# A decoder layer's cross attention rewritten as a stream of equal slots

## The chip, the cores and the metric

One Trainium2 chip, one of its cores. Times are device microseconds of one execution of the whole program; the time given for a kernel is the median of its runs. The engines are TensorE (PE, with its weight loads PEld), VectorE (DVE), ScalarE (ACT), GpSimd (POOL) and SyncE (SP, which only issues transfers here).

## What is computed

A decoder layer on x of shape [16, 256, 512] in float32: differential self attention, then cross attention to a context of [16, 256, 512], then a mixture of eight experts with a shared expert. The change touches the middle stage, which is, per batch element:

```python
x = x + _L0_xattn_ref(_layernorm(x, axis=-1), ctx_2048, ctx_2048)
# inside, with b=16, h=8 heads, d=256, m=n=512, c=256:
qh = q.reshape(b * h, d // h, m); kh = k.reshape(b * h, d // h, -1); vh = v.reshape(b * h, c // h, -1)
qk = jnp.einsum('bdm,bdn->bmn', qh, kh) * scale
sm = jax.nn.softmax(qk, axis=-1)
ret = jnp.einsum('bmn,bcn->bcm', sm, vh)
```

So a head has 32 rows of the sequence as its inner dimension, and its score matrix is 512 by 512. The rows that leave the stage are normalised again, transposed, and multiplied with the router's weights (the logits), because the next stage routes rows to experts.

## The kernel before

Three functions run one after the other: `differential_attention`, `cross_attention`, `mlp`. Each writes out an in-order program for every engine, with semaphores between them; there is no planner. `cross_attention` goes over the 16 batch elements, one step for each.

**The work of one batch element.** TensorE computes the scores twice. Scores by query (`scores_by_query`, L1512): 32 products of 96 by 128 by 512, each into one bank of PSUM (`m_ps`), from which VectorE takes the row maximum (`maxima`, L1382). The 32 maxima are negated, transposed by TensorE (`turn_max`), copied by ScalarE and placed by two small transfers of SyncE into two extra rows of the stacked queries (`place_max`, L1059). Scores by key (`scores_by_key`, L1557): 32 products of 98 by 128 by 512 with the maximum already subtracted, into one of two banks (`e_ps`), from which ScalarE takes the exponential (L1298) into `probs`. Four of these make a quad; there are eight quads for an element. For each quad, TensorE then adds the weighted values (`sum_values`, L1571) and the sums of the probabilities (`sum_probs`, L1579), four products each.

The operands are stacked in three parts (high, low, high) so that the products keep float32 accuracy: ScalarE makes the high parts (`query_hi_part`, `context_hi_part`), GpSimd the low parts (`lo_parts`), and SyncE issues 24 transfers of 128 KB, twelve for the queries and twelve for the keys (`stack`, L1051), into one of three slots of `q_st` and `k_st`.

**After the sums.** ScalarE copies both sums out (`weighted_values`, L1243 and L1244), VectorE inverts the sums in two halves of 256 columns (`invert`, L1399), GpSimd multiplies and adds the residual (`residual`, L1176 and L1178), VectorE takes the statistics (L1355), GpSimd the deviation, ScalarE normalises (`normalise_x2`, L1271), TensorE transposes (`turn_x2`), ScalarE and VectorE split the result into a high and a low part (`split_hi_part`, `split_lo_part`), TensorE computes the logits and turns them. The transposes, the turned maxima and the logits share two banks (`t_ps`).

**The order of the work.** Step b does the quads of element b, the scores by query and the maxima of element b+1, the rows after the sums of element b-1, and the loading, splitting and stacking of element b+2. In step b the scores by query are dealt out over the eight quads by a table, and on TensorE one quad q looks so:

```python
BEATS = [3, 4, 5, 5, 4, 4, 7, 0]
# if q == 3: turn_x2; 5: logits; 6: turn_logits; 7: context_turned(b + 2), turn_max(b + 1)
for j in range(4):
    # one score by query of b + 1 while any is left, then one score by key of quad q + 1 of b
sum_values(q)
# the scores by query that are left
sum_probs(q)
```

At q = 7 there is no score by query and no next quad, so the first quad of element b+1 starts in the next step, behind a wait for the placed maxima (`nm_placed`). A prologue prepares elements 0 and 1 and computes all scores by query of element 0 alone; an epilogue finishes element 15.

ScalarE's queue also issues transfers that belong to the next stage: each expert's weights are rearranged from `weights` to `w_exp` in DRAM by 44 pieces of two transfers each (`arrange_piece`, L125 with runs of at most 512 bytes, eight for each of 128 rows, and L127 with rows of 2 KB), three pieces in a step, at quads 0, 3 and 6; eight fills (`fill_piece`); and in steps 0 to 5 one clearing transfer of 3.3 MB (`clear_rows`, L1275). At its end ScalarE waits for all of them (`prepared`).

Of the kernel before, what the change touches and what calls it, by code (L numbers as in the profile page):

```python
# [28 lines left out]
F32 = mybir.dt.float32  # L29
# [109 lines left out]
PREPARED = 16 * (2 * len(expert_pieces()) + E + SLOTS_IN)  # L139
# [789 lines left out]
def cross_attention(nc, x1, context, router, ident, x2, x3, xt, logits_out, weights, w_exp, x_sorted, prepared):  # L929

    M_ITEMS, E_ITEMS, QUAD_ITEMS = 32, 32, 8
    PSLOTS = 4
    BEATS = [3, 4, 5, 5, 4, 4, 7, 0]
    with ExitStack() as ctx:
# [30 lines left out]
        mx = sb("mx", [P, XHEADS * XC], F32)  # L965
# [13 lines left out]
        t_ps = [ps(f"t{i}") for i in range(2)]  # L979
        m_ps = [ps(f"m{i}") for i in range(2)]  # L980
# [3 lines left out]
        consts, fills, gw_step = sem("consts"), sem("fills"), sem("gw_step")  # L984
# [7 lines left out]
        t_full = [sem(f"t_full{i}") for i in range(2)]  # L992
        t_free = [sem(f"t_free{i}") for i in range(2)]
        m_full = [sem(f"m_full{i}") for i in range(2)]
        m_free = [sem(f"m_free{i}") for i in range(2)]
# [12 lines left out]
        def steps(eng, prologue, step, epilogue):  # L1008

            T = Ring(2)
            prologue(T)
            for b in range(B):
                step(T, b, b % 3, b // 3, older=b >= 2, prev=b >= 1, nxt=b + 1 < B, after=b + 2 < B)
            epilogue(T)

        def later(slot, use, n):

            return (slot + n) % 3, use + (slot + n) // 3
# [4 lines left out]
        def _(sp):  # L1026
            sp.dma_start(idf[:], ident).then_inc(consts, 16)
            sp.dma_start(flat(gw_raw[:]), router).then_inc(consts, 16)
# [3 lines left out]
            def load(n):  # L1032
# [4 lines left out]
                sp.wait_ge(lo_ready, n * 2 + 2)  # L1037
# [3 lines left out]
            def stack(n, slot, which):  # L1041


                st, hi, lo, order = ((q_st, qh, ql, (0, 1, 0)), (k_st, kh, kl, (0, 0, 1)))[which]
                if which == 0:
                    sp.wait_ge(st_used, n + 1)
                    sp.sem_inc(passed, 1)
                sp.wait_ge(lo_ready, n * 2 + which + 3)
# [4 lines left out]

            def place_max(T, slot):

                s, u = T.take()
                sp.wait_ge(t_free[s], u + 2)
                for pt in range(2):
                    sp.dma_start(q_st[96 + pt:97 + pt, slot, :, :].bitcast(F32),  # L1059
# [6 lines left out]

            def store_xt(T, n):
                for _ in range(2):
                    s, u = T.take()
                    sp.wait_ge(t_free[s], u + 2)  # L1070
                    sp.sem_inc(passed, 1)
                sp.dma_start(rows(xt[0], n), flat(tr_hi[:]).bitcast(F32)).then_inc(xt_stored, 16)
                sp.dma_start(rows(xt[1], n), flat(tr_lo[:]).bitcast(F32)).then_inc(xt_stored, 16)
                T.skip(1)
# [6 lines left out]
            def store_logits(T, n):  # L1081
                s, u = T.take()
                sp.wait_ge(t_free[s], u + 2)
# [3 lines left out]
            def prologue(T):  # L1087
                load(0)
                stack(0, 0, 0)
                stack(0, 0, 1)  # L1090
                for _ in range(2):
                    s, u = T.take()
                    sp.wait_ge(t_free[s], u + 2)
                load(1)
                stack(1, 1, 0)
                stack(1, 1, 1)
                T.skip(2)
                place_max(T, 0)

            def step(T, b, slot, use, older=True, prev=True, nxt=True, after=True):  # L1100
                if after:
                    load(b + 2)
                if prev:
                    store_x2(b - 1)
                for t in range(NT):
                    sp.dma_start(x1r_sb[:, t, :], rows(x1, b * NT + t)).then_inc(x1r_loaded, 16)
                if after:
                    stack(b + 2, (slot + 2) % 3, 0)
                if prev:
                    store_x3(b - 1)  # L1110
                    store_xt(T, b - 1)
                if after:
                    stack(b + 2, (slot + 2) % 3, 1)
                if prev:
                    store_logits(T, b - 1)
                if after:
                    T.skip(2)
                if nxt:
                    place_max(T, (slot + 1) % 3)

            def epilogue(T):
                store_x2(B - 1)
                store_x3(B - 1)
                store_xt(T, B - 1)
                store_logits(T, B - 1)
                sp.wait_ge(x2_stored, B * 32 + 1)
                sp.wait_ge(xt_stored, B * 32 + 1)
                sp.wait_ge(lg_stored, B * 16 + 1)
                sp.wait_ge(x3_stored, B * 32 + 1)

            steps(sp, prologue, step, epilogue)

        @block.gpsimd
        def _(pool):
# [26 lines left out]
            def lo_parts(n):  # L1161

                pool.wait_ge(hi_ready, n * 2 + 1)
                g.tensor_tensor(flat(ql[:]), flat(xn[:]), flat(qh[:]).bitcast(F32), ALU.subtract).then_inc(lo_ready, 1)
# [1191 lines left out]
```

## Time and profile before

| what | value |
|---|---|
| runs of before | 3438.89, 3455.82, 3457.29 us; median 3455.82 |
| the profiled execution, its own time | 3445.72 us |
| its span, first to last instruction | 3443.6 us |
| self attention, up to the cross attention's first instruction | 1294.5 us |
| cross attention, from there to the next stage's first transfer | 1294.5 to 2162.7, so 868.2 us |
| experts | 2162.7 to the end, 1280.9 us |
| busy in the whole span | PE 3127.0 (91%), DVE 2074.9 (60%), ACT 1652.5 (48%), POOL 681.5 (20%) |
| granted TensorE clock, mean | 0.960 |

The stages don't overlap: each begins when every engine has finished the one before. A share of the whole span is therefore a mean over three stages with different limits, and the cross attention is read from stretches of its own. A matmul's end is modelled, and matmuls overlap, so a busy TensorE can still be waiting at every second instruction; the distance from one start to the next says more. Issuing a transfer is not counted as busy on ScalarE.

### The profile page before, as it was taken

The numbers are of one execution on the slowest core, as the hardware profiler recorded it, in microseconds if no ns is written. First come the engines' busy times: TensorE is split into PE (matmuls) and PEld (weight loads), VectorE is DVE, ScalarE is ACT, GpSimd is POOL, SyncE is SP. The second block draws the span as 40 slices with busy tenths as digits, with TensorE's granted clock in tenths as the row PEclk, the third lists the DMA queues.
The fourth block names the chain that finished last, engine by engine and source line by source line (L and its number), as shares of the span: only waits on it lengthen the run. The fifth ranks groups of instructions, "written<-read, shape, count | busy, mean of one in ns | idle before, by whom it ended". The sixth has DMA issues, their size and how long they took to land. (4 is left out here: it accounts for less than half of the span.)

```text
span 3443.6 us, 54208 instructions
## 1 busy us (share of the span) xinstructions
PE 3127.0 (91%) x20386; PEld 2148.2 (62%) x20386; DVE 2074.9 (60%) x3376; ACT 1652.5 (48%) x2781; POOL 681.5 (20%) x767
## 2 busy tenths in 40 slices
PE   4999999999999983888888887699999999999999
PEld 3666666666666641333333332588899999988887
DVE  3776776776777643666666664444566666555544
ACT  2455555555555541455555554333466666533332
POOL 1222222222222202222222211163000000011100
PEclk8999999999999995899999999899999999999999
DMA  4334434433433404777765551687366666676642
GB/s 108 61 74 83 79 68 85 80 68 76 83 75 71 79 26 121 228 226 230 198 181 167 149 155 64 228 318 248 145 240 241 246 238 248 232 257 208 213 154 74
DMA packets 288280, 527.06 MB, mean 153 GB/s; under 512 B 70408, under 2 KB 154120, under 8 KB 282904
## 3 DMA queue, kind: packets, MB, share of 16 engines
q1 hardware_dynamic: 217672, 356.46, 38.2%
q0 software_dynamic: 18416, 128.86, 10.2%
q10 hardware_dynamic: 51936, 38.28, 3.6%
q8 instruction: 167, 2.74, 0.3%
q14 instruction: 89, 0.73, 0.1%
HBM read 294.82 MB, written 130.55 MB: 124 GB/s over the span
## 5 line engine op out<-in xcount | busy, mean ns | idle before, releaser
L552 ACT ACTIVATE d_probs<-d_e 128x512 f32<-128x512 f32 x768 | 417.3, 596 | 422.4 <-PE d_e L825 280.0
L673 DVE TENSOR_REDUCE d_mx<-d_m 128x2 f32<-128x512 f32 (+1 forms) x768 | 493.3, 684 | 163.0 <-PE d_m L858 162.0
L2026 DVE TENSOR_TENSOR f_w_lo<-f_raw,f_w_hi 128x1536 fp32r<-128x1536 f32 (+1 forms) x205 | 350.0, 1707 | 271.2 <-ACT f_w_hi L1972 271.1
L1382 DVE TENSOR_REDUCE c_mx<-c_m 128x1 f32<-128x512 f32 x512 | 329.0, 679 | 191.4 <-PE c_m L1512 191.3
L1298 ACT ACTIVATE c_probs<-c_e 128x512 f32<-128x512 f32 x512 | 289.7, 599 | 212.0 <-PE c_e L1557 196.1
L2219 PE MATMUL f_bank<-f_xh,f_w_hi 128*128 128x512 f32 (+2 forms) x1640 | 341.5, 330 | 22.6 <-DVE f_w_lo L2026 20.3
L1972 ACT CAST f_w_hi<-f_raw 128x1536 fp32r<-128x1536 f32 (+1 forms) x205 | 295.6, 1442 | 125.1 <-PE f_bank L2237 111.4
L2219 PE MATMUL f_bank<-f_xh,f_w_lo 128*128 128x512 f32 (+2 forms) x1640 | 338.7, 329 | 0.0
L2219 PE MATMUL f_bank<-f_xl,f_w_hi 128*128 128x512 f32 (+2 forms) x1640 | 338.3, 328 | 0.0
L2219 PEld LDWEIGHTS f_bank<-f_xh,f_w_hi 128*128 128x128 f32 (+1 forms) x1640 | 263.1, 184 | 56.8 <-issue 23.0
L1512 PE MATMUL c_m<-c_k_st,c_q_st 96*128 96x512 f32 x512 | 251.3, 497 | 28.7 <-DVE c_mx L1382 20.7
L2219 PEld LDWEIGHTS f_bank<-f_xh,f_w_lo 128*128 128x128 f32 (+1 forms) x1640 | 259.1, 185 | 27.7
L2219 PEld LDWEIGHTS f_bank<-f_xl,f_w_hi 128*128 128x128 f32 (+1 forms) x1640 | 259.0, 185 | 27.7
L1557 PE MATMUL c_e<-c_q_st,c_k_st 98*128 98x512 f32 x512 | 222.7, 448 | 55.6 <-ACT c_probs L1298 28.9
L2001 ACT CAST f_h_hi<-f_h 128x512 fp32r<-128x512 f32 (+2 forms) x205 | 102.3, 499 | 332.7 <-DVE f_h L2175 332.7
L2237 PE MATMUL f_bank<-f_w_hi,f_h_hi 128*128 128x512 f32 (+1 forms) x586 | 229.5, 392 | 1.5 <-DVE f_acc L2049 1.5
L2237 PE MATMUL f_bank<-f_w_lo,f_h_hi 128*128 128x512 f32 (+1 forms) x586 | 229.2, 391 | 0.0
L2237 PE MATMUL f_bank<-f_w_hi,f_h_lo 128*128 128x512 f32 (+1 forms) x586 | 228.2, 389 | 0.0
L1512 PEld LDWEIGHTS c_m<-c_k_st,c_q_st 96*128 96x128 f32 x512 | 101.8, 199 | 197.9 <-DVE c_mx L1382 134.6
L811 PE MATMUL d_e<-d_q_st,d_k_st 50*128 50x512 f32 x768 | 193.8, 499 | 32.1 <-ACT d_probs L552 30.1
L847 PE MATMUL d_m<-d_k_st,d_q_st 48*128 48x128 f32 (+1 forms) x2048 | 203.0, 296 | 11.1 <-DVE d_mx L673 7.7
L877 PE MATMUL d_o<-d_probs,d_v_sb 128*32 128x512 f32 x1536 | 210.2, 621 | 0.0
(195 smaller groups left out, 4894.2 us busy)
## 6 DMA issues: line engine op xcount, KB each, us to landing
f_raw<-weights_in SPq DMA_DIRECT2D x88, 768.0 KB, 5.3
d_q_st<-d_q_tr SPq DMA_DIRECT2D x128, 256.0 KB, 5.6
x_sorted_scratch<-c_zrow ACTq DMA_DIRECT2D x6, 3328.0 KB, 11.2
f_rows_in<-x_sorted_scratch SPq DMA_DIRECT2D x78, 256.0 KB, 3.1
y_sorted_scratch<-f_acc SPq DMA_DIRECT2D x78, 256.0 KB, 2.4
d_x_sb<-x_in SPq DMA_DIRECT2D x64, 256.0 KB, 4.6
d_q_st<-d_q_tr SPq DMA_DIRECT2D x128, 128.0 KB, 5.3
c_q_st<-c_qh SPq DMA_DIRECT2D x128, 128.0 KB, 3.4
```

The lines of the kernel that those rows point to most:

```text
L552: a.activation(probs[:, g % PSLOTS, gi, :], e_ps[e % 2][:], ACT.Exp, scale=HD ** -0.5).then_inc(e_free[e % 2], 1)
L673: v.tensor_reduce(mx[:, h % 2, br, first:first + count, t], m_ps[slot][:].rearrange("p (a k) -> p a k", a=count), AX_X, ALU.max).then_inc( ...
L847: mm(m_ps[banks_[br][0]][:, a * n:a * n + n], q_st[lo:hi, s, first + a, t * P:t * P + P], k_st[lo:hi, par, half * HALF_G + gi, 0:n], start ...
L877: ins = mm(o_ps[to:to + 32, :], v_sb[:, h // 2 % SLOTS, kt, h % 2 * HALF_G + 2 * gp + g2, :], probs[:, g % PSLOTS, 2 * g2 + br, :], start= ...
L1298: a.activation(probs[:, ps_, j, :], e_ps[s][:], ACT.Exp, scale=XROWS ** -0.5).then_inc(e_free[s], 1)
L1382: v.tensor_reduce(mx[:, i:i + 1], m_ps[s][:], AX_X, ALU.max).then_inc(m_free[s], 1)
L1512: mm(m_ps[s][:], q_st[0:96, slot, h, c * P:c * P + P], k_st[0:96, slot, h, :], start=True, stop=True).then_inc(m_full[s], 1)
L1557: mm(e_ps[s][:], k_st[0:98, slot, 4 * t + j, c * P:c * P + P], q_st[0:98, slot, 4 * t + j, :], start=True, stop=True).then_inc(e_full[s], 1)
L1972: a.copy(w_of(w_hi, u), raw_of(u)).then_inc(w_hi_done, 1)
L2026: v.tensor_tensor(w_of(w_lo, u), raw_of(u), w_of(w_hi, u).bitcast(F32), ALU.subtract).then_inc(w_lo_done, 1)
L2219: ins = mm(dst, w[:, col:col + u.width], x[:, at % 2, c, 0:u.tokens], start=(m == 0), stop=(m == len(parts) - 1))
L2237: ins = mm(y_of(u.kind, u.n, t)[:], part[0:u.width, s, t * P:t * P + P], w[0:u.width, at:at + D], start=(u.first and m == 0), stop=(u.last ...
```

## The change

Every engine now runs the same loop over slots, eight to a batch element, with a fixed assignment of every piece of work to a slot of some step. There is no prologue or epilogue of another form: three steps ahead of element 0 and two after element 15 run the same code with the parts left out that have no element.

- Scores by query: four in every slot, alternating with the four scores by key of the next quad, across the border of a step too. They run three slots ahead of the step: slots 5 to 7 of step b take the first twelve of element b+2, slots 0 to 4 of the next step its other twenty. `m_ps` has three banks in place of two, `mx` two buffers.
- One bank in place of two for all transposes, turned maxima and logits (`t_ps`).
- On TensorE the order within a slot is the eight scores, the turned maxima (slot 5), both sums of the quad, then the slot's other transposes or logits.
- ScalarE takes two exponentials of a quad, then the slot's copies out of PSUM, then the other two, then the rest.
- The rows after the sums spread over two further steps (the transposed rows and the logits of element n come in steps n+1 and n+2); the inversion is done in quarters of 128 columns.
- Loading starts one element earlier; SyncE stacks keys before queries; GpSimd makes the context's low part before the queries'.
- The 44 pieces and 8 fills are issued by GpSimd (pieces in slots 0, 2 and 5), which at its end waits for them; the six clearing transfers stay on ScalarE.

The core of the diff:

```diff
-    M_ITEMS, E_ITEMS, QUAD_ITEMS = 32, 32, 8
-    PSLOTS = 4
-    BEATS = [3, 4, 5, 5, 4, 4, 7, 0]
+    M_ITEMS, QS, BEAT, EARLY = 32, 8, 4, 3
+    M_BANKS = 3
+    PSLOTS, AHEAD = 4, 3
...
-        t_ps = [ps(f"t{i}") for i in range(2)]
-        m_ps = [ps(f"m{i}") for i in range(2)]
+        t_ps = ps("t")
+        m_ps = [ps(f"m{i}") for i in range(M_BANKS)]
...
+        def steps(step):
+            for b in range(-AHEAD, B + 2):
+                for q in range(QS):
+                    step(b, q)
+        def quad_after(b, q):
+            g = QS * b + q + 1
+            return g if 0 <= g < QS * B else None
+        def scores_in(b, q):
+            n, first = (b + 1, BEAT * (q + EARLY)) if q < QS - EARLY else (b + 2, BEAT * (q - QS + EARLY))
+            return [(n, i) for i in range(first, first + BEAT)] if live(n) else []
...
         def _(sp):
+            load_rows(0)
+            load_context(0)
+            def step(b, q):
+                if q == 0 and live(b + 2):
+                    stack(b + 2, 1)
+                    stack(b + 2, 0)
+                if q == 1 and live(b - 2):
+                    store_xt(b - 2)
+                if q == 2 and b >= -2 and live(b + 3):
+                    load_context(b + 3)
+                if q == 4 and live(b - 2):
+                    store_logits(b - 2)
+                if q == 4 and live(b - 1):
+                    store_x2(b - 1)
+                if q == 4 and live(b):
+                    load_residual(b)
+                if q == 5 and live(b + 1):
+                    place_max(b + 1)
+                if q == 6 and live(b - 1):
+                    store_x3(b - 1)
+                if q == 7 and live(b + 4):
+                    load_rows(b + 4)
...
         def _(pool):
+            def step(b, q):
+                if q == 1 and live(b - 1):
+                    residual(b - 1, 0)
+                if q == 3 and live(b - 1):
+                    residual(b - 1, 1)
+                if q == 3 and live(b + 3):
+                    reciprocal_deviation(0, b + 3)
+                if q == 4 and live(b - 1):
+                    reciprocal_deviation(1, b - 1)
+                if live(b) and q in (0, 2, 5):
+                    arrange_piece(pool, 3 * b + (0, 2, 5).index(q), weights, w_exp, prepared)
+                if q == 3 and B - E <= b < B:
+                    fill_piece(pool, b - B + E, weights, w_exp, prepared)
+                if q == 6 and live(b + 3):
+                    context_lo_part(b + 3)
+                if q == 7 and live(b + 3):
+                    query_lo_part(b + 3)
+            pool.wait_ge(prepared, PREPARED)
...
         def _(act):
             def context_hi_part(n):
+                if n:
+                    act.wait_ge(stacked[(n - 1) % 3], (n - 1) // 3 * 384 + 384)
...
+            def step(b, q):
+                g = quad_after(b, q)
+                if g is not None:
+                    exponentials(g, (0, 1))
+                if q == 0 and live(b - 1):
+                    weighted_values(b - 1, 1)
+                if q == 4 and live(b):
+                    weighted_values(b, 0)
+                if q in (1, 2) and live(b + 2):
+                    context_out(b + 2, q - 1)
+                if q == 0 and live(b - 2):
+                    split_hi_part(b - 2, 1)
+                if q == 7 and live(b - 1):
+                    split_hi_part(b - 1, 0)
+                if q == 3 and live(b - 2):
+                    logits_out(b - 2)
+                if q == 4 and live(b - 2):
+                    turned_logits_out(b - 2)
+                if g is not None:
+                    exponentials(g, (2, 3))
+                if q == 2 and 0 <= b < SLOTS_IN:
+                    clear_rows(b)
+                if q == 5 and live(b + 1):
+                    max_out(b + 1)
+                if q == 5 and live(b - 1):
+                    normalise_x2(b - 1)
+                if q == 5 and live(b + 3):
+                    context_hi_part(b + 3)
+                if q == 7 and live(b + 3):
+                    query_hi_part(b + 3)
...
         def _(dve):
+            def step(b, q):
+                scores = scores_in(b, q)
+                maxima(scores[:2])
+                if q == 5 and live(b + 1):
+                    negate(b + 1)
+                if q == 0 and live(b - 1):
+                    invert(b - 1, 1, (0,))
+                if q == 0 and live(b - 2):
+                    split_lo_part(b - 2, 1)
+                if q == 1 and live(b - 1):
+                    invert(b - 1, 1, (1, 2))
+                if q == 2 and live(b - 1):
+                    invert(b - 1, 1, (3,))
+                if q == 3 and live(b + 3):
+                    x1_statistics(b + 3)
+                if q == 4 and live(b - 1):
+                    x2_statistics(b - 1)
+                if q in (5, 6) and live(b):
+                    invert(b, 0, ((0, 1), (2, 3))[q - 5])
+                if q == 7 and live(b - 1):
+                    split_lo_part(b - 1, 0)
+                if q == 7 and live(b + 3):
+                    x1_normalise(b + 3)
+                maxima(scores[2:])
...
         def _(pe):
+            def step(b, q):
+                g, scores = quad_after(b, q), scores_in(b, q)
+                for j in range(4):
+                    if scores:
+                        score_by_query(*scores[j])
+                    if g is not None:
+                        score_by_key(g, j)
+                if q == 5 and live(b + 1):
+                    turn_max(b + 1)
+                if live(b):
+                    sum_values(QS * b + q)
+                    sum_probs(QS * b + q)
+                if q in (0, 1) and live(b + 2):
+                    context_turned(b + 2, q)
+                if q == 2 and live(b - 2):
+                    logits(b - 2)
+                if q == 3 and live(b - 2):
+                    turn_logits(b - 2)
+                if q in (6, 7) and live(b - 1):
+                    turn_x2(b - 1, q - 6)
```

The first score by query of an element waits on TensorE for all 24 stacking transfers of its slot; the first score by key waits for the placed maxima.

## Rows read from the trace of the kernel before

**Rows 1.** Busy time by stretch, four stages; columns: stretch, engines' busy us, PEclk, DMA share, GB/s.
```profile
1294.50:1371.10 76.60, 27.04 (x51) 12.99 (x51) 26.48 (x47) 6.43 (x11) 22.71 (x14) 0.50 0.48 116
1371.10:2103.00 731.90, 632.53 (x3260) 260.29 (x3259) 479.52 (x737) 390.19 (x696) 171.92 (x170) 0.94 0.65 185
2103.00:2162.70 59.70, 37.41 (x195) 14.57 (x194) 14.94 (x18) 25.71 (x48) 10.48 (x14) 0.79 0.22 82
2162.70:3443.60 1280.90, 1251.71 (x6992) 1094.76 (x6992) 696.13 (x834) 563.56 (x773) 189.89 (x209) 0.99 0.62 220
```

**Rows 2.** The same view, two of the fifteen steps (PE, PEld, DVE, ACT, POOL busy).
```profile
1616.00:1664.00 48.00, 41.17 (x220) 17.26 (x219) 32.42 (x51) 26.44 (x47) 12.10 (x12) 0.96 0.82 243
...
1859.00:1910.00 51.00, 44.50 (x220) 17.95 (x219) 32.86 (x51) 26.69 (x48) 12.10 (x12) 0.90 0.60 161
```

**Rows 3.** Timeline, all engines, one quad of the step that starts at 1616.
```profile
1623.24 0.50 PE L1512 MATMUL c_m<-c_k_st,c_q_st 96*128 96x512 f32 x1
...
1624.08 2.42 ACT L1298 ACTIVATE c_probs<-c_e 128x512 f32<-128x512 f32 x4 [2.48 <-PE c_e L1557]
...
1625.80 1.06 PE L1571 MATMUL c_o<-c_probs,c_vt 128*32 128x512 f32 x8
...
1627.65 0.50 PE L1512 MATMUL c_m<-c_k_st,c_q_st 96*128 96x512 f32 x1
```

**Rows 4.** Timeline, TensorE alone, around the turn of that step and later in it.
```profile
1610.76 1.09 PE L1495 MATMUL c_t<-c_idf,c_ctx_sb 128*128 128x128 f32 x8
...
1615.69 0.73 PE L1557 MATMUL c_e<-c_q_st,c_k_st 98*128 98x512 f32 x2 [1.30 <-DMA c_q_st<-c_nm_t]
...
1634.65 1.09 PE L1495 MATMUL c_t<-c_idf,c_x3n 128*128 128x128 f32 x8 [1.47 <-ACT c_x3n L1271]
...
1646.46 0.74 PE L1532 MATMUL c_t<-c_tr_hi,c_gw 128*128 128x256 f32 x4
```

**Rows 5.** Who waited for whom, 1371 to 2163; columns: total us, times, longest us.
```profile
ACT c_probs L1298 <- PE c_e L1557: 196.1, 124, 5.3
DVE c_mx L1382 <- PE c_m L1512: 185.6, 123, 7.0
...
PEld c_m L1512 <- DVE c_mx L1382: 119.1, 225, 1.6
```

**Rows 6.** Groups by line, 1371 to 2163: the reciprocals.
```profile
L1399 DVE RECIPROCAL c_l_sb<-c_l_sb 128x256 f32<-128x256 f32 x64 | 111.3, 1742 | 77.4 <-ACT c_l_sb L1244 77.4
```

**Rows 7.** Single lines, issue time in ns min/median/max: table transfers, and GpSimd's own.
```profile
L125 ACTq DMA_DIRECT2D w_exp_scratch<-weights_in x40: 497/587/624, 1376.4 to 2010.3; - x40
...
L127 ACTq DMA_DIRECT2D w_exp_scratch<-weights_in x40: 615/819/2449, 1377.1 to 2011.0; - x40
...
L1923 POOL DMA_DIRECT2D f_rows_in<-x_scratch x32: 546/582/814, 2163.6 to 2357.2; - x32
```

**Rows 8.** Stacking: us from issue to landing (the last figure), and SyncE's timeline.
```profile
c_k_st<-c_kh SPq DMA_DIRECT2D x128, 128.0 KB, 3.8
...
1601.12 6.68 SPq L1051 DMA_DIRECT2D c_k_st<-c_kh  x8
1607.85 2.58 SPq L1051 DMA_DIRECT2D c_k_st<-c_kl  x4
...
1635.32 5.68 SPq L1051 DMA_DIRECT2D c_q_st<-c_qh  x4
...
1643.87 2.53 SPq L1051 DMA_DIRECT2D c_q_st<-c_qh  x4
```

**Rows 9.** Timeline at the head of the cross attention.
```profile
1330.10 2.52 SPq L1051 DMA_DIRECT2D c_k_st<-c_kl  x4
...
1370.20 1.22 PE L1557 MATMUL c_e<-c_q_st,c_k_st 98*128 98x512 f32 x2 [3.15 <-DMA c_q_st<-c_nm_t]
```

**Rows 10.** Timeline at its tail, and the next stage's first transfer.
```profile
2140.86 1.04 PE L1579 MATMUL c_l<-c_probs,c_ones 128*32 128x512 f32 x8
...
2162.73 0.39 SPq L1842 DMA_DIRECT2D f_acc<-logits_scratch  x1
```

More of the change, by code:

```diff
@@ L1006, in cross_attention, with live, turns_in, uses @@
         passed = sem("passed")
[L1008 to L1021, printed above, removed]
+        def steps(step):
+            for b in range(-AHEAD, B + 2):
+                for q in range(QS):
+                    step(b, q)
+        def live(n):
+            return 0 <= n < B
+        def quad_after(b, q):
[4 more added lines that the diff above has]
+            return [(n, i) for i in range(first, first + BEAT)] if live(n) else []
+        def turns_in(b, q):
+            n, name = {0: (b + 2, ("context", 0)), 1: (b + 2, ("context", 1)), 2: (b - 2, ("logits", 0)),
+                       3: (b - 2, ("turned", 0)), 5: (b + 1, ("max", 0)), 6: (b - 1, ("rows", 0)),
+                       7: (b - 1, ("rows", 1))}.get(q, (-1, None))
+            return [(n, *name)] if live(n) else []
+        def uses():
+            t, m = [], []
+            def step(b, q):
+                m.extend(scores_in(b, q))
+                t.extend(turns_in(b, q))
+            steps(step)
+            return {**{at: (n % M_BANKS, n // M_BANKS) for n, at in enumerate(m)},
+                    **{(name, batch, k): n for n, (batch, name, k) in enumerate(t)}}
+        PLACE = uses()
         block = ctx.enter_context(nc.Block())
@@ L1121, in epilogue, with load_residual @@
[L1121 to L1131, printed above, removed]
+            def load_residual(n):
+                for t in range(NT):
+                    sp.dma_start(x1r_sb[:, t, :], rows(x1, n * NT + t)).then_inc(x1r_loaded, 16)
@@ L1133, in _ @@
+            steps(step)
+            sp.wait_ge(x2_stored, B * 32 + 1)
+            sp.wait_ge(xt_stored, B * 32 + 1)
+            sp.wait_ge(lg_stored, B * 16 + 1)
+            sp.wait_ge(x3_stored, B * 32 + 1)
         @block.gpsimd
@@ L1180, in prologue @@
-            def prologue(T):
-                for n in range(2):
-                    reciprocal_deviation(0, n)
-                    lo_parts(n)
-            def step(T, b, slot, use, older=True, prev=True, nxt=True, after=True):
-                if prev:
-                    residual(b - 1)
-                if after:
-                    reciprocal_deviation(0, b + 2)
-                if prev:
-                    reciprocal_deviation(1, b - 1)
-                if after:
-                    lo_parts(b + 2)
@@ L1201, in _ @@
+            steps(step)
+            pool.wait_ge(prepared, PREPARED)
         @block.scalar
@@ L1203, in _ @@
             a = nc.scalar
-            act.wait_ge(consts, 32)
+            act.wait_ge(set_up, 32)
             act.wait_ge(fills, 6)
@@ L1341, in _ @@
+            steps(step)
+            act.wait_ge(set_up, 32 + 16 * SLOTS_IN)
         @block.vector
@@ L1477, in _ @@
+            steps(step)
         @block.tensor
@@ L1516, in turn_max, with sum_probs @@
+            def sum_probs(g):
+                n, q = divmod(g, QS)
+                t, c = divmod(q, XC)
+                if c == 0 and n * NT + t:
+                    pe.wait_ge(sums_out, (n * NT + t) * 2)
+                for j in range(4):
+                    ins = mm(l_ps[32 * j:32 * j + 32, :], ones[:], probs[:, g % PSLOTS, j, :],
+                             start=(c == 0), stop=(c == XC - 1))
+                ins.then_inc(p_free[g % PSLOTS], 1)
+            def turn_max(n):
                 pe.wait_ge(nm_ready, n + 1)
-                transposes(T, [nm[:]])
@@ new lines, in turn_logits, with step @@
+            def turn_logits(n):
+                pe.wait_ge(t_free, PLACE["logits", n, 0] + 2)
+                pe.sem_inc(passed, 1)
+                transposes(("turned", n, 0), [lg_t[:, t * P:t * P + P] for t in range(NT)])
+            def step(b, q):
+                g, scores = quad_after(b, q), scores_in(b, q)
+                for j in range(4):
+                    if scores:
[15 more added lines that the diff above has]
+                    turn_x2(b - 1, q - 6)
@@ L1629 @@
+            steps(step)
 class Unit:
```

483 lines of the change are left out of this document (136 added, 347 removed).

## The prediction

> **What bounds the kernel now.** I read the stretches first. The three stages don't overlap, so only the cross attention can change [rows 1]: a head of 76.6 us up to the first exponential, fifteen steps that take 731.9 us from one element's first exponential to the next one's (48.8 us each), and the last step with its tail, 59.7 us. The profiled execution took 3445.7 us, 2.1 us more than its span and 10.1 us less than the median of the runs; the sum below is made against it.
>
> Then the steps one by one. None of the engines is full [rows 2]: in 48 us VectorE is busy 32.4, ScalarE 26.4, GpSimd 12.1, and the 16 DMA engines 0.82 of the time in a step that also clears rows, 0.60 in a later one. TensorE shows 41.2, but its matmuls overlap, so I look at starts. Where a quad runs undisturbed, four scores by query, four by key and sixteen products of the sums take 4.41 us from start to start, and ScalarE works 2.42 of it [rows 3]. Eight such quads are 35.3 us. The step takes 48.8, so some 13 us go elsewhere.
>
> The timeline shows where [rows 4]: TensorE does transposes while no exponentials run, waits 1.30 us for the placed maxima before a step's first score by key, and waits 1.47 us for the normalised rows with every later score queued behind that wait. The waits agree [rows 5]: ScalarE waits 196.1 us in all for scores by key and VectorE 185.6 us for scores by query, while TensorE's weight loads wait 119.1 us for VectorE to free one of the two score banks. Both followers wait for TensorE and TensorE waits for them in turn: it is the order of work that bounds the steps, no engine.
>
> At the places where TensorE pauses the clock also falls: a step of 51 us has a granted clock of 0.90, one of 48 us 0.96 [rows 2], where 1.00 is 2.4 GHz.
>
> **The change part by part, for one steady step.**
>
> The equal slots: 8 x 4.41 = 35.3 us [rows 3]. The order of eight alternating scores and then the sums is that of the undisturbed quad, and it now goes on across the border of a step.
>
> TensorE's other work runs with nothing beside it on TensorE, so it is added whole: eight transposes of the context 1.09 us, eight of the rows 1.09, the logits two groups of 0.74, together 1.5, and the three small turns (maxima, logits) at an eighth of 1.09 each, 0.4 [rows 4]. Sum 4.1 us. ScalarE's exponentials of the next slot are late by as much, so VectorE and ScalarE gain room there and lose nothing.
>
> The third score bank: the 119.1 us of rows 5 are 7.9 us in a step, but most lies inside quads whose length the exponentials set. With three banks the third score of a slot need not wait for the first maximum. I cost it at nothing; it could give 0.1 us a slot, 0.8 a step, which goes into the low end.
>
> The single transpose bank: each use must now be emptied before the next. The uses stand in different slots, 4.41 us or more apart, and each is emptied by one or two copies, so slots hide it. If VectorE's copy of the low part is late, TensorE waits with the next slot's scores behind it. I allow 0.5 us a step for slots 0 and 7, where that copy is behind an inversion or the split of the same slot, and 0.5 more for slot 5, where ScalarE has the normalisation and the context's high part on top of four exponentials. These 1.0 us are an estimate between nothing and 3 us, the two waits of rows 4 staying as they are.
>
> The inversion in quarters: four of 1742 ns become eight [rows 6]. Each costs between a half, 871 ns, and the whole; I take 0.95 us because most of the time must go with the columns, so VectorE has 33.0 us of work in place of 32.4. It fits in 40 us.
>
> The wait for the placed maxima: they are now turned in slot 5 and needed in slot 7. The transfer, whose wait was 1.30 us [rows 4], has a slot and a half as cover. What is late next, if that cover goes, is the first quad's exponentials, one for one.
>
> Table transfers leave ScalarE: 3 x (0.587 + 0.819) = 4.2 us of its queue in a step [rows 7], exponentials standing behind them. ScalarE has room, and its new waits are those above, so this is worth nothing by itself here; it is part of why ScalarE keeps up. On GpSimd no row of before shows this shape. Its plain transfer of 128 rows costs 0.582 us [rows 7]. A piece has 8 x 128 short runs and up to 128 longer ones: 1.1 us if the count doesn't matter (two issues at the minimum of 0.546), 5.2 us if 1152 runs cost in proportion. I take 1.6, nearer the single row there is. Three are 4.8 us and GpSimd comes to 17 of 40 us; at 5.2 each it comes to 28. Behind them in its queue stand the residual, the deviations and the low parts, for which SyncE's stacking waits; each has slots to spare at either end, so I cost it at nothing. The Trainium skill, page "DMA: Bandwidth & Descriptors", section "Issuing engines are not separate DMA queues", says that transfers started by any engine run on the same 16 DMA engines and that another issuer saves only the time to issue. By that rule the move frees these 4.2 us of ScalarE and not one byte of traffic; the first rival stands on the DMA share itself.
>
> SyncE's stacking is what comes nearest. Its 24 issues took 11.1 us for the queries and 9.3 for the keys in a step with clearing, and a transfer lands 3.8 us after its issue [rows 8]: 24.2 us in all. They start about when slot 0 starts and are needed at slot 5, which is 5 x 4.41 + 3 for the transposes, logits and turns on the way, 25 us later. That is just enough. In the six steps with clearing I add 2 us each, 12 us.
>
> So a steady step is 35.3 + 4.1 + 1.0 = 40.4 us; fifteen are 606, with the 12 for stacking 618. At the beginning the clock stands at 0.50, that is 1.2 GHz [rows 1], and some two slots of the first step run at about twice their length; I add 5. That makes 623 in place of 731.9: 109 us less.
>
> Head: the last stacking issue of element 0 began by 1330.1 and the first score by key stood at 1370.2 [rows 9], 32 maxima later. The same 24 transfers, the same 32 maxima and the same placing remain, with twelve scores of element 1's before it that mostly fit into waits. I take 0, bounds -3 and +4. Tail: from the last sums at 2140.9 to the next stage at 2162.7 [rows 10] there is one chain through all engines; one transpose bank and more reciprocals lengthen it by some 2 us, and the last step, without scores by query, loses about as much in waits. I take 0, bounds -4 and +4.
>
> The sum: 3445.7 - 109 = 3337 for an execution like the profiled one; a median like before's would be 3347. I predict 3340.
>
> **The rivals.**
>
> *The transfers bound the steps.* In a step with clearing the DMA engines are busy 0.82 x 48 = 39.4 us [rows 2]; in 40.4 us they would have to be at 0.97. If they don't get above 0.82, the six steps stay at 48 and 6 x 5.6 = 34 us are lost: 3374. For it: SyncE's issues already stretch there, 5.68 us for four [rows 8]. Against: a busy share grows with waiting, and the other nine steps have 0.60.
>
> *VectorE becomes the bound.* 33.0 us of work, and its queue now waits in order for ScalarE's copies and for the first score of each slot. At 1.2 us a slot the step is 42.6: 15 x 2.2 = 33 us lost, 3373. For it: it is the fullest follower. Against: three banks let TensorE run ahead.
>
> *The waits only change place.* At 1 us more in each slot, 8 in a step, the step is again 48.8 and the time 3446. This would be a change that doesn't do what it says. Against it stands that in rows 5 both followers wait for TensorE.
>
> *GpSimd's queue sets the pace, and the kernel is slower.* Its place is the pieces in slots 0, 2 and 5 ahead of the low parts; a late low part delays the stacking, and that the scores. It decides where 12.1 us and three pieces exceed 48.8, at 12.2 us a piece, over twice the proportional price. At 15 us the step is 57.1 and the time 15 x 8.3 = 125 us above before, 3571. The Trainium skill, page "SBUF — State Buffer", section "SBUF: two separate sides", says that GpSimd can't write descriptors while VectorE runs an operation that takes the port they share. In rows 7 the longest such issue is 814 ns against a median of 582, which by itself is far from that point.
>
> **How the numbers follow.** Forecast 0.55, transfers 0.2, VectorE 0.15, no gain 0.05, GpSimd 0.05. Low end: no stall, no stacking loss and the banks' 0.8 us in half of the steps, 15 x 39.0 + 5 = 590, so 142 us less, 3304, and a little less for the spread of runs: 3300. High end: both middle rivals in part, 3395. A difference of 0.5%, 17 us, is about what a measurement of this kernel can tell from no change. Faster by more than that: 0.9; within it 0.05; slower 0.05.
>
> **What would show it.** Right: steps of 40 to 43 us with a granted clock near 1.00; VectorE near 80% busy in them; TensorE's waits for the score banks nearly gone; issue of a piece on GpSimd 1 to 5 us; first score by key near 1370; the experts unchanged at 1281. Wrong: the first score by query of an element waiting for stacking in every step; VectorE without idle time; ScalarE waiting as long for scores by key as before; GpSimd busy through the step.

## The result and the profile after

The changed kernel takes 3308.05 us (median of 4 runs, 3305.04 to 3310.59) beside 3453.94 for the kernel before (4 runs): a ratio of 0.9579, 95% interval 0.9562 to 0.9595. The profiled execution took 3307.93 us, span 3306.1. Line numbers in a view are those of the kernel that the view is of.

By stretch (stretch, busy us of PE, PEld, DVE, ACT, POOL, PEclk, DMA share, GB/s): fifteen steps from one element's first exponential to the next one's, the last step with the tail, the experts.

```profile
1366.70:1966.30 599.60, 562.07 (x3221) 257.91 (x3220) 457.77 (x779) 361.23 (x689) 230.55 (x254) 0.96 0.75 223
1966.30:2025.30 59.00, 38.44 (x225) 15.99 (x224) 17.10 (x26) 27.61 (x54) 11.07 (x16) 0.84 0.27 101
2025.30:3306.00 1280.70, 1251.52 (x6992) 1094.52 (x6992) 696.21 (x834) 563.45 (x773) 188.63 (x209) 0.99 0.63 220
```

Beside [rows 1], the steps went from 731.9 to 599.6 us, 132.3 less; the first exponential comes 4.4 us earlier (1366.7 for 1371.1); the last stretch is 0.7 shorter; the experts are as before. That is all of the 137.5 us between the two spans. (Between the medians it is 146, since before's profiled execution lay 8 us under its median of these runs.)

But the steps are not all alike. By the distance between first exponentials, the six that clear rows take 42.2, 43.9, 44.1, 44.3, 44.3 and 44.9 us; of the nine after them seven take 37.5 or 37.6 and the last two 37.2 and 35.7. The same view for one of each kind:

```profile
1497.00:1541.00 44.00, 39.11 (x219) 18.09 (x218) 31.50 (x55) 24.77 (x47) 16.52 (x18) 0.92 0.82 261
...
1780.70:1818.20 37.50, 36.65 (x221) 16.95 (x220) 31.43 (x55) 24.43 (x47) 17.17 (x19) 1.00 0.76 218
```

The work in the two is nearly the same; what differs is the granted clock, and a wait shown below. Against [rows 2], TensorE's granted clock in the late step is 1.00, which is 2.4 GHz, throughout, and VectorE is busy for 84% of it.

Who waited for whom, 1370 to 2030 (total us, times, longest us):

```profile
ACT c_probs L1282 <- PE c_e L1470: 235.8, 166, 7.9
...
DVE c_mx L1373 <- PE c_m L1460: 107.5, 83, 6.8
PEld c_e L1470 <- ACT c_probs L1282: 94.5, 248, 2.5
...
PE c_m L1460 <- DMA c_q_st<-c_qh: 24.9, 6, 6.1
```

Both followers still wait for TensorE, as in [rows 5], ScalarE even longer than the 196.1 us of before. Of the other direction one half is gone: the 119.1 us that TensorE's weight loads waited for VectorE's maxima are 1.1 us now, the last figure of this group by line (1366.7 to 1998). The other half, weight loads that wait for ScalarE to free a bank, stays (94.5 us).

```profile
L1460 PEld LDWEIGHTS c_m<-c_k_st,c_q_st 96*128 96x128 f32 x470 | 92.9, 198 | 70.5 <-DMA c_q_st<-c_qh 30.4 <-issue 27.1 <-DVE c_mx L1373 1.1
```

The same line has a new releaser in first place: the stacked queries, 30.4 us. TensorE's matmuls in a late step show how little of all this is left between slots (timeline; a bracket is idle time before the group):

```profile
1695.38 0.50 PE L1460 MATMUL c_m<-c_k_st,c_q_st 96*128 96x512 f32 x1
...
1697.69 0.30 PE L1443 MATMUL c_t<-c_idf,c_nm 128*128 128x128 f32 x1
...
1699.78 0.50 PE L1460 MATMUL c_m<-c_k_st,c_q_st 96*128 96x512 f32 x1
...
1701.58 0.50 PE L1470 MATMUL c_e<-c_q_st,c_k_st 98*128 98x512 f32 x1 [0.36 <-ACT c_probs L1282]
...
1704.35 0.66 PE L1443 MATMUL c_t<-c_idf,c_x3n 128*128 128x128 f32 x4
1704.76 0.48 PE L1460 MATMUL c_m<-c_k_st,c_q_st 96*128 96x512 f32 x1
...
1709.40 0.48 PE L1460 MATMUL c_m<-c_k_st,c_q_st 96*128 96x512 f32 x1
...
1713.94 0.63 PE L1443 MATMUL c_t<-c_idf,c_ctx_sb 128*128 128x128 f32 x4 [0.19 <-DVE c_tr_lo L1396]
1714.32 0.48 PE L1460 MATMUL c_m<-c_k_st,c_q_st 96*128 96x512 f32 x1
```

Slots 5, 6, 7 and 0 start at 1695.38, 1699.78, 1704.76 and 1709.40 and the next at 1714.32: 4.40, 4.98, 4.64 and 4.92 us. The two waits, 0.36 and 0.19 us, are the only ones of the matmuls in these four slots.

In a step that clears rows, SyncE's queue and TensorE look so (two timelines; ScalarE issued the clearing transfer at 1512.87):

```profile
1501.11 5.22 SPq L1082 DMA_DIRECT2D c_k_st<-c_kh  x8
1506.37 3.07 SPq L1082 DMA_DIRECT2D c_k_st<-c_kl  x4
1509.49 2.61 SPq L1082 DMA_DIRECT2D c_q_st<-c_qh  x4
1512.14 3.97 SPq L1082 DMA_DIRECT2D c_q_st<-c_ql  x4
1516.16 8.38 SPq L1082 DMA_DIRECT2D c_q_st<-c_qh  x4
...
1528.81 0.80 PE L1460 MATMUL c_m<-c_k_st,c_q_st 96*128 96x512 f32 x1 [4.40 <-DMA c_q_st<-c_qh]
```

In a late step, which clears nothing, the last two groups of four take 2.5 us each:

```profile
1796.69 2.53 SPq L1082 DMA_DIRECT2D c_q_st<-c_ql  x4
1799.26 2.52 SPq L1082 DMA_DIRECT2D c_q_st<-c_qh  x4
```

So from the first stacking issue to the start of slot 5's scores it took 1528.81 - 1501.11 = 27.7 us, where TensorE had been there after 23.3. Such a wait stands in each of the six steps, 24.9 us together (the last line of the waits above). The granted clock is 0.50 from 1528.4 to 1535.2, and slot 5 takes 6.2 to 6.6 us in these steps for 4.7. The six steps take 38.7 us more than six late ones, 6.5 on average (4.7 to 7.4).

### The profile page after: what moved, and what is told of

Same layout as the page of the kernel before. It is cut to its first block and busy times, and to the rows that moved or that the text cites. A ratio compares the mean times of both kernels' runs of the same rounds, so it can differ in the third digit from the quotient of the medians.

```text
span 3306.1 us, 54476 instructions
## 1 busy us (share of the span) xinstructions
PE 3057.9 (92%) x20386; PEld 2150.6 (65%) x20386; DVE 2061.3 (62%) x3440; ACT 1627.2 (49%) x2781; POOL 743.8 (22%) x855
## 3 DMA queue, kind: packets, MB, share of 16 engines
q1 hardware_dynamic: 217672, 356.46, 39.3%
## 5 line engine op out<-in xcount | busy, mean ns | idle before, releaser
L1373 DVE TENSOR_REDUCE c_mx<-c_m 128x1 f32<-128x512 f32 x512 | 321.0, 675 | 130.8 <-PE c_m L1460 130.2
L1282 ACT ACTIVATE c_probs<-c_e 128x512 f32<-128x512 f32 x512 | 282.7, 607 | 239.7 <-PE c_e L1470 239.3
L2139 PEld LDWEIGHTS f_bank<-f_xh,f_w_lo 128*128 128x128 f32 (+1 forms) x1640 | 259.0, 185 | 27.7
L2139 PEld LDWEIGHTS f_bank<-f_xl,f_w_hi 128*128 128x128 f32 (+1 forms) x1640 | 258.8, 185 | 27.7
L1460 PE MATMUL c_m<-c_k_st,c_q_st 96*128 96x512 f32 x512 | 228.2, 456 | 50.0 <-DMA c_q_st<-c_qh 47.2
L1918 ACT ACTIVATE f_act_g<-f_bank 128x512 f32<-128x512 f32 (+2 forms) x205 | 98.1, 479 | 205.7 <-PE f_bank L2139 205.7
```

Source lines behind the costliest of these rows:

```text
L1282: a.activation(probs[:, g % PSLOTS, j, :], e_ps[e % 2][:], ACT.Exp, scale=XROWS ** -0.5).then_inc(e_free[e % 2], 1)
L1373: v.tensor_reduce(mx[:, n % 2, i:i + 1], m_ps[s][:], AX_X, ALU.max).then_inc(m_free[s], 1)
L1460: mm(m_ps[s][:], q_st[0:96, n % 3, h, c * P:c * P + P], k_st[0:96, n % 3, h, :], start=True, stop=True).then_inc(m_full[s], 1)
L2139: ins = mm(dst, w[:, col:col + u.width], x[:, at % 2, c, 0:u.tokens], start=(m == 0), stop=(m == len(parts) - 1))
```

## The experiments

The kernel before was run again beside these: its medians there were 3448.0 us (7 runs) and, for the last three, 3452.66 (19 runs). The ratios are to these, so differences of a few microseconds between kernels are read from their steps.

Theory: the gain is the closed gaps of TensorE, and the changed kernel loses some 6.5 us in each clearing step because the clearing transfer stands against the last stacking transfers. Rivals: the DMA engines are full in those steps, so the loss moves with the bytes; or what helped was the issues taken from ScalarE, or the third bank.

**Clearing later in the step**, behind the context's high part.

```diff
-                if q == 2 and 0 <= b < SLOTS_IN:
-                    clear_rows(b)
...
+                if q == 5 and 0 <= b < SLOTS_IN:
+                    clear_rows(b)
```

> The changed kernel with the six clearing transfers issued in slot 5, behind the context's high part, in place of slot 2. Theory: in steps 0 to 5 the last stacking transfers land late because the clearing transfer, issued in slot 2, shares the DMA engines with them; in slot 5 it finds them landed. Those steps fall from 44.3 us to 38 to 40 and the time to 3270 to 3285. Rival 1, the DMA engines are simply full in a step that also clears: the steps stay at 44, the time near 3308. Rival 2, it is the early steps' low clock: no change either.

3275.59 us, ratio 0.9502 (0.9487 to 0.9518). The six steps take 37.2 to 38.5 us. Nearly the same bytes go in these steps, and the DMA share of two of them (from one element's first exponential to the next one's) is well above the 0.82 of [rows 2] and of the changed kernel's step:

```profile
1444.40:1482.80 38.40, 37.01 (x221) 17.03 (x220) 31.60 (x54) 24.48 (x48) 16.51 (x18) 1.00 0.96 287
1482.80:1521.30 38.50, 36.95 (x221) 17.00 (x220) 31.72 (x54) 24.47 (x48) 16.48 (x18) 1.00 0.98 302
```

So the engines were not full at 0.82. It was the order in which the transfers met: TensorE's matmuls waited 24.9 us for the stacked queries in the changed kernel and wait 0.8 here. What is left against the next run, 5.6 us in the six steps, goes with waits of TensorE, up to 1.5 us, for the placed maxima, whose transfers now follow the clearing.

**Clearing in steps 14 and 15**, which stack nothing.

```diff
-                if q == 2 and 0 <= b < SLOTS_IN:
-                    clear_rows(b)
+                if q in (1, 3, 6) and b >= B - 2 and b < B:
+                    clear_rows(3 * (b - B + 2) + (1, 3, 6).index(q))
```

> The changed kernel with the six clearing transfers issued in steps 14 and 15, three in each, when stacking is over. Theory: steps 1 to 5 become like steps 6 to 12, 37.6 us, step 0 about 39 with its low clock, and the last two steps and the tail stay within 3 us: 3265 to 3275. Rival, full DMA engines: the same gain in the early steps, but the last two steps are longer by several us each, 3280 or more. Rival, low clock alone: the early steps stay above 42 and the time near 3308.

3269.91 us, ratio 0.9487 (0.9471 to 0.9503). The early steps take 35.8 to 37.8 us. Of the two that now clear, step 14 takes 36.4 us for 35.7, and step 15 with the tail 59.0 as before. The stretch that held the clearing has nearly the full clock (the changed kernel's stretch of 1367 to 1630 has 0.91):

```profile
1367.00:1630.00 263.00, 257.18 (x1508) 117.50 (x1508) 215.66 (x370) 169.01 (x321) 108.14 (x118) 0.99 0.75 208
```

The clearing's place cost 38 us between the medians, 40 between the spans, and this version has the lowest median of all that were run.

**The same in the kernel before:** clearing in its steps 14 and 15.

```diff
-                    if q == 2 and b < SLOTS_IN:
-                        clear_rows(b)
+                    if q in (1, 3, 6) and b >= B - 2:
+                        clear_rows(3 * (b - B + 2) + (1, 3, 6).index(q))
```

> The kernel before with its clearing moved from the first six steps to the last two, as in the run of the new kernel that gained 38 us. Theory: before, a step of 48 us has time for the stacking even beside the clearing, so the collision is one that the new kernel's shorter steps brought about: 3440 to 3450 us, within 8 us of before. Rival: the collision was in the kernel before already and cost about the same there: 3410 to 3420.

3447.01 us, ratio 0.9986 (0.9974 to 0.9999): at most 0.3%. In the two profiled executions the first six steps take 287.0 us for 293.3, and the fifteenth 50.2 for 46.6. Steps of 48 us had time for the stacking beside the clearing: in neither execution does TensorE wait for stacked operands. The collision became costly only when the steps shrank.

**Pieces and fills back on ScalarE** in the changed kernel, at the same slots, behind the slot's last two exponentials; the final wait for them goes with them.

```diff
-                if live(b) and q in (0, 2, 5):
-                    arrange_piece(pool, 3 * b + (0, 2, 5).index(q), weights, w_exp, prepared)
-                if q == 3 and B - E <= b < B:
-                    fill_piece(pool, b - B + E, weights, w_exp, prepared)
...
+                if live(b) and q in (0, 2, 5):
+                    arrange_piece(act, 3 * b + (0, 2, 5).index(q), weights, w_exp, prepared)
+                if q == 3 and B - E <= b < B:
+                    fill_piece(act, b - B + E, weights, w_exp, prepared)
```

> The changed kernel with the 44 pieces and 8 fills issued by ScalarE again, in the same slots, behind the slot's four exponentials. Theory (the stream of slots brings the gain, and ScalarE has room): at most 1 us a step, 3308 to 3325. Rival (the move of the table transfers brings a large part): three pieces of 1.4 us or more stand ahead of exponentials in every step, 4.2 us x 15 = 63 us, 3371 or more.

3314.52 us, ratio 0.961 (0.9594 to 0.9626), against 0.9579 (0.9562 to 0.9595): the intervals just touch, so the times alone hardly show a difference; the spans differ by 7.1 us and the late steps by more than they vary. Late steps take 38.3 to 40.0 us in place of 37.5. The loss is in slot 5, up to 5.6 us for 4.7, where ScalarE also normalises and makes the context's high part; slots 0 and 2 lose nothing. In every other late step the clock falls too:

```profile
1665.10:1703.50 38.40, 36.62 (x221) 16.96 (x220) 31.48 (x55) 24.57 (x48) 12.18 (x12) 1.00 0.78 221
1703.50:1743.50 40.00, 38.20 (x221) 17.23 (x219) 31.48 (x55) 24.68 (x47) 12.18 (x12) 0.96 0.76 209
```

The six clearing steps lose nothing more (39.3 to 45.0): TensorE still waits for the stacked queries there, 20.2 us together.

**The move to GpSimd alone, in the kernel before:** one piece at the start of GpSimd's step, two and the fill behind its low parts.

```diff
-                    if q in (0, 3, 6):
-                        arrange_piece(act, 3 * b + q // 3, weights, w_exp, prepared)
...
+                arrange_piece(pool, 3 * b, weights, w_exp, prepared)
...
+                arrange_piece(pool, 3 * b + 1, weights, w_exp, prepared)
+                arrange_piece(pool, 3 * b + 2, weights, w_exp, prepared)
```

> The kernel before with one part of the change: its table transfers are issued by GpSimd (one piece at the step's start, two and the fill behind the low parts of its quads), the order of the work as before. Theory: before, ScalarE waits 196.1 us for scores by key, so its queue has room and 4.2 us a step off it are mostly absorbed; GpSimd has about as much idle time. 3430 to 3450 us against some 3448, and ScalarE's waits for scores by key grow. Rival: the issues stand on the path, four of them in each step, and 4.2 us a step come back: 15 x 4.2 = 63 us less, about 3385.

3450.28 us, ratio 0.9997 (0.9987 to 1.0006). The expected growth of ScalarE's waits doesn't show in this view, 198.0 us for 196.1:

```profile
ACT c_probs L1304 <- PE c_e L1559: 198.0, 122, 6.7
```

The view counts all idle time before an exponential as waiting, the issues in it too. ScalarE's idle time in the fifteen steps is 346.6 us here (735.2 less 388.7 busy) for 341.7 before, although some 63 us of issues are gone from its queue: nothing came back, and where they had stood ScalarE now waits. The issues were no part of the bound before; they would be a small one after.

**Two banks for the scores by query.**

```diff
-    M_BANKS = 3
+    M_BANKS = 2
```

> The changed kernel with two banks for the scores by query in place of three. Theory: in the slots where VectorE takes a slot's last two maxima only when the next slot has begun (0, 5, 6, 7), the next scores wait for it by 0.2 to 0.6 us: 1 to 2 us a step, 3320 to 3340. Rival 1, the third bank is what carries the stream: most slots are longer by 1 us, 8 us a step, 3420 or more. Rival 2, it is worth nothing: 3308.

3316.9 us, ratio 0.9616 (0.96 to 0.9632), less of a loss than expected. Late steps take 38.6 us, with 0.10 to 0.17 more in seven of the eight slots, and the old wait is back:

```profile
PEld c_m L1460 <- DVE c_mx L1373: 103.2, 274, 1.5
```

That is nearly the 119.1 us of [rows 5], and yet it costs 1.0 us a step: most of this wait lies beside others. The six clearing steps (38.0 to 46.9) lose nothing by it.

**Two slots ahead in place of three;** on each engine that handles the maxima, their negation, turn, copy and placing move from slot 5 to 6 like the last line.

```diff
-    M_ITEMS, QS, BEAT, EARLY = 32, 8, 4, 3
+    M_ITEMS, QS, BEAT, EARLY = 32, 8, 4, 2
...
-                if q == 5 and live(b + 1):
+                if q == 6 and live(b + 1):
```

> The changed kernel with its scores by query two slots ahead in place of three; the maxima are turned and placed in slot 6 instead of 5, clearing as in the change. Theory: TensorE needs the stacked queries one slot, 4.3 us, later, so the six steps lose some 2 to 4 us less each, but the placed maxima are late for slot 7 or 0 and every step pays 1 to 3 us: the late steps 38.5 to 40.5 us in place of 37.5, the six early ones 41 to 43, together 3305 to 3325. Rival: the third slot ahead is not needed, late steps stay at 37.5 and the six early ones lose 4 us less: 3285.

3335.33 us, ratio 0.9663 (0.9645 to 0.9682): slower than either theory said. In late steps, 39.7 or 40.6 us, the loss is of the size expected but has another cause (timeline): in slot 6 the negation of the maxima on VectorE meets the context's low part on GpSimd.

```profile
1788.76 2.36 POOL L1179 TENSOR_TENSOR c_kl<-c_ctx_sb,c_kh 128x1024 fp32r<-128x1024 f32 x1 [3.03 <-ACT c_kh L1239]
...
1789.26 1.90 DVE L1382 SCALAR_TENSOR_TENSOR c_nm<-c_mx 128x32 fp32r<-128x32 f32 x1
...
1791.44 0.41 PE L1444 MATMUL c_t<-c_idf,c_nm 128*128 128x128 f32 x1 [1.24 <-DVE c_nm L1385]
1791.78 1.94 PE L1485 MATMUL c_o<-c_probs,c_vt 128*32 128x512 f32 x8
```

The negation takes 0.18 us in slot 5 of the changed kernel. Here it takes 1.90 to 1.91 in all seven late steps, and each time it ends 0.05 us after the GpSimd operation that it started beside. At 0.18 us it would have been done before TensorE came to it at 1790.20 (1791.44 less the wait). So this run doesn't tell what the third slot ahead is worth in a late step; that rival stays open. After the wait the eight products of the sums take 1.94 us for 1.06; four of the late steps, those of 40.6 us, have such a stretch at half clock.

In the clearing steps, 41.5 to 47.0 us, the later deadline cut TensorE's wait for the queries from 24.9 us to 7.6 and yet gained nothing. The timelines of SyncE and ScalarE say why:

```profile
1564.48 8.51 SPq L1083 DMA_DIRECT2D c_q_st<-c_qh  x4
...
1574.83 2.08 SPq L1070 DMA_DIRECT2D c_ctx_sb<-context_in  x2
...
1581.26 1.04 ACT L1239 CAST c_kh<-c_ctx_sb 128x1024 fp32r<-128x1024 f32 x1 [4.90 <-DMA c_ctx_sb<-context_in]
```

The context's load stands behind the stretched stacking in SyncE's queue, and ScalarE's cast waits for it with exponentials behind it, 35.0 us in the six steps. The later deadline for one transfer only passed the delay to the next one of the queue.

## Why the prediction came out as it did

Forecast 3340 us, measured 3308. The mechanism was the one forecast, the order of work: the gaps of TensorE closed, and of the other parts of the change the third bank is worth some 9 us and the move of the pieces some 7, by the spans of the runs above. No run takes out the order itself, nor alternation, earlier loading or the spread of the rows one by one, so how the rest divides among them is not shown. Two terms of the sum were mis-sized, in opposite directions.

- **The equal slots**, taken as 4.41 us: the slot with no side work (slot 4) takes 4.30 from exponential to exponential, and with two banks 4.40. The third bank, "costed at nothing", is worth the 0.1 us a slot that the forecast named as its low end.
- **TensorE's other work and the stalls**, 4.1 and 1.0 us: from slot 7 to slot 6 the exponentials of a late step stand 4.64, 4.92, 4.64, 5.19, 4.49, 4.30, 4.72 and 4.64 us apart. Over eight times 4.30 that is 3.1 us for both terms together. Added whole, the side work was put too high, since the next group starts before it ends: four transposes show 0.66 us, and the next product starts 0.41 us after them (1704.35 and 1704.76 above). The waits that show are 0.19 us for the single transpose bank and 0.36 for ScalarE behind its fullest slot. So the steady step is 37.5 us, not 40.4: 15 x 2.9 = 43.5 us too much.
- **Stacking beside clearing**, 2 us a step and 5 for a slow start, 17 in all: measured 263.7 - 6 x 37.5 = 38.7 us. The step that failed is the estimate "24.2 us needed, 25 us later". It was 27.7 needed and 23.3 later: the last four issues took 8.38 us where [rows 8] had 2.53, and the slots ran faster than reckoned. The low clock after each wait, which the sum left out, made it larger. The slow start cost less than its 5 us: with clearing moved to the end, one slot of the first step takes 6.52 us at a granted clock of 0.64, where the next step's takes 4.69 at 1.00. The whole first step still takes only 36.5 us, as it has no earlier rows to finish. The Trainium skill, page "DMA: Bandwidth & Descriptors", section "Queues, rings and completion order", says that each DMA engine takes turns between the queues that have work, a packet at a time; the stretched issues agree, though no view here shows packets taking turns.
- **Reciprocals**, taken as 0.95 us a quarter, measured 0.924 (rows below). VectorE's step is 31.4 us, not 33.0, which the reciprocals explain for 0.2 only: the times of its single operations add up to 35.1 us a step in both kernels and overlap more in the changed one.
- **Pieces on GpSimd**, taken as 1.6 us with bounds 1.1 and 5.2: 0.92 and 0.53 us, so 1.45. That they are "worth nothing by itself" held in the kernel before; in the changed kernel's late steps they are worth 0.7 to 2.5 us.
- **Head and tail**, both 0: the head came 4.4 us earlier, just beyond its bound. Part of that is spread: in the other traces of the changed kernel the first exponential stands at 1365.4 to 1368.9. The tail is 0.7 shorter. There the two halves of the rows go one after the other through the single bank, 2.7 us apart.

The steady steps were put 43.5 us too high and the clearing steps 21.7 too low (17 for 38.7); the last two steps are 2.1 us shorter than the others, head and tail 5.1 shorter than forecast. Together that is 29 us, the way from 3337 to 3308. That the forecast lies within 1% is partly luck: half of its largest error was made up by the clearing steps.

The groups by line for the reciprocals (1366.7 to 1998) and TensorE's timeline in the tail, then SyncE's:

```profile
L1392 DVE RECIPROCAL c_l_sb<-c_l_sb 128x128 f32<-128x128 f32 x124 | 110.5, 924 | 29.0 <-ACT c_l_sb L1258 29.0
...
2014.53 1.12 PE L1443 MATMUL c_t<-c_idf,c_x3n 128*128 128x128 f32 x4 [7.51 <-ACT c_x3n L1288]
2017.19 1.09 PE L1443 MATMUL c_t<-c_idf,c_x3n 128*128 128x128 f32 x4 [1.55 <-DVE c_tr_lo L1396]
...
2025.27 0.39 SPq L1762 DMA_DIRECT2D f_acc<-logits_scratch  x1
```

Of the rivals, the one on transfers was half right: six steps did lose, but to an order of transfers and not to a DMA share that could not pass 0.82, since with the clearing moved by three slots it reached 0.98. VectorE at 84% did not become the bound. The waits did not merely change place, although one sign that the forecast gave for being wrong did appear: ScalarE waits longer for scores by key than before, 235.8 us for 196.1. It was a poor sign. In the fifteen steps ScalarE's whole idle time fell from 341.7 us, issues included, to 238.4 (stretch less busy time); it has room, and what it still waits is mostly for TensorE. GpSimd, busy 17 of 37.5 us, did not set the pace. The longest issue of a piece's first transfer on GpSimd was 989 ns against a median of 922; the lock that the Trainium skill, page "SBUF — State Buffer", section "SBUF: two separate sides", describes for GpSimd's descriptors left no mark in that. What did hold two of these engines up was VectorE's negation beside GpSimd's own arithmetic, in the run two slots ahead.

What stays open: whether the 6.5 us of a clearing step could also be had by smaller clearing transfers in the same place, which wasn't tried, and whether two slots ahead would do if the negation kept clear of GpSimd's low part.

## What to carry to other kernels

Where several engines wait for one another in turn and none is full, try equal slots with work running ahead: here they closed the gaps, and the slot's length could be read off beforehand, to 0.1 us, from the one stretch that already ran undisturbed. Once the steps are shorter, look again at every bulk transfer that used to hide in them: here the first new wait came from a transfer of 3.3 MB that had cost at most 0.3%, and moving it was worth another 38 us. Move such a transfer out of the way of a queue with a deadline; shifting the deadline here only made the next entry of that queue late. And when a small operation is moved to another slot, look at what the other engines do in that slot.

## What the runs showed of the hardware

The bytes of the pieces and fills are the same from either issuer, and the packets are not. The page's queues of the kernel before (packets, MB, share of 16 engines):

```profile
q0 software_dynamic: 18416, 128.86, 10.2%
q10 hardware_dynamic: 51936, 38.28, 3.6%
```

and of the changed kernel, where q0 also carries the pieces and fills that GpSimd issues and q10 only the clearing:

```profile
q0 software_dynamic: 24176, 146.69, 12.8%
q10 hardware_dynamic: 10080, 20.45, 1.7%
```

17.83 MB left q10 with 41,856 packets and came to q0 with 5,760. The time of the DMA engines did not fall with the number: 1.9 points less of 3443.6 us on one queue, 2.6 points more of 3306.1 on the other, about 70 us either way. The Trainium skill, page "DMA: Bandwidth & Descriptors", section "Issuing engines are not separate DMA queues", says that another issuer saves only the time to issue; these bytes and shares agree.

The cost of an issue on GpSimd is far from proportional to the number of runs: 1024 short ones took 0.92 us, up to 128 rows 0.53 (issue ns, min/median/max):

```profile
L125 POOL DMA_DIRECT2D w_exp_scratch<-weights_in x40: 523/922/989, 1373.1 to 1900.0; - x40
...
L127 POOL DMA_DIRECT2D w_exp_scratch<-weights_in x40: 522/532/568, 1373.9 to 1900.9; - x40
```

And an issue on SyncE isn't a fixed price: the stacking's median is 0.60 us, and while a clearing transfer was under way four of them took 8.38.

A VectorE operation can wait inside its own duration. The negation of the maxima takes 0.18 us when GpSimd is not at arithmetic. Started beside a GpSimd operation it lasted until 0.04 to 0.05 us after that one's end: seven times 1.90 to 1.91 us in the run two slots ahead, and in the kernel before, where another instruction negates beside the residual, 0.36 to 0.66 in the fifteen steps. No wait is printed for it; only the longer duration tells.
